# Attention rows by transposes of the product with v, summed on VectorE and scaled on GpSimd

**Profiler page.** The page is one execution under the profiler, slowest core; times in us unless marked ns, Lnnn a source line. Parts: engine busy times, 40 slices in busy tenths (PEclk is TensorE's granted clock), DMA queues, the critical chain, the costliest instruction groups (busy, mean ns, idle before and its releaser), DMA issues. The chain is left out here.

```text
span 5498.2 us, 75548 instructions
## 1 busy us (share of the span) xinstructions
PE 4866.1 (89%) x23936; PEld 3653.1 (66%) x23936; DVE 4503.7 (82%) x7803; ACT 3602.5 (66%) x7666; POOL 2448.2 (45%) x1540
## 2 busy tenths in 40 slices
PE   7999899999999996776777779989898989898987
PEld 6888788888888885555555545555555655565655
DVE  4333588888888885677776789999999999999998
ACT  3333577777777774223232248888888888888887
POOL 1000000000000002344333448898989898989897
PEclk9999999999999998888888889999999999999999
DMA  5665433333333332232322234444444444444443
GB/s 191 208 212 194 134 93 93 92 89 86 88 93 93 92 89 84 88 115 97 112 94 92 79 118 133 146 140 147 137 149 140 146 140 146 137 152 137 149 137 122
DMA packets 471612, 684.72 MB, mean 125 GB/s; under 512 B 99889, under 2 KB 230961, under 8 KB 471218
## 3 DMA queue, kind: packets, MB, share of 16 engines
q1 hardware_dynamic: 471218, 679.89, 39.8%
HBM read 478.43 MB, written 201.33 MB: 124 GB/s over the span
## 5 line engine op out<-in xcount | busy, mean ns | idle before, releaser
L1615 PE MATMUL p_bank<-p_g_h,p_win 128*128 128x512 f32 (+1 forms) x3328 | 1419.8, 427 | 96.3 <-DVE p_total L1525 84.0
L1615 PE MATMUL p_bank<-p_g_l,p_win 128*128 128x512 f32 (+1 forms) x3328 | 1318.6, 396 | 0.0
L1354 POOL TENSOR_TENSOR p_total<-p_total,p_bent 128x512 f32<-128x512 f32 x800 | 1147.2, 1444 | 213.0 <-ACT p_bent L1419 213.0
L1615 PEld LDWEIGHTS p_bank<-p_g_h,p_win 128*128 128x128 f32 (+1 forms) x3328 | 631.8, 190 | 462.3 <-issue 278.3
L605 DVE TENSOR_REDUCE p_nmax<-p_score 128x1 f32<-128x1024 f32 x512 | 627.2, 1225 | 165.7 <-PE p_score L484 165.6
L1344 POOL TENSOR_TENSOR p_g_l<-p_full,p_g_h 128x512 fp32r<-128x512 f32 (+1 forms) x416 | 710.1, 1707 | 89.6 <-ACT p_g_h L1386 77.1
L572 ACT ACTIVATE p_e_h<-p_turned 128x512 fp32r<-128x512 f32 x1024 | 556.6, 597 | 291.0 <-PE p_turned L496 290.8
L1615 PEld LDWEIGHTS p_bank<-p_g_l,p_win 128*128 128x128 f32 (+1 forms) x3328 | 634.6, 191 | 100.4
L855 POOL MEMSET p_ident<- 128x128 f32 x1 | 0.2, 205 | 1525.4 <-POOLq L362 1525.4
L612 DVE TENSOR_TENSOR p_e_l<-p_turned,p_e_h 128x512 fp32r<-128x512 f32 x1024 | 655.9, 682 | 10.7 <-ACT p_e_h L572 2.1
L562 ACT ACTIVATE p_expd<-p_score,p_nmax 128x1024 f32<-128x1024 f32 x512 | 574.1, 1121 | 11.0 <-DVE p_nmax L605 11.0
(11 more groups left out here) (196 smaller groups left out, 8480.5 us busy)
## 6 DMA issues: line engine op xcount, KB each, us to landing
p_win<-chosen SPq DMA_DIRECT2D x416, 256.0 KB, 2.8
p_win<-chosen SPq DMA_DIRECT2D x416, 192.0 KB, 3.1
p_f_win<-feat_rows SPq DMA_DIRECT2D x208, 256.0 KB, 3.7
p_f_win<-feat_rows SPq DMA_DIRECT2D x208, 192.0 KB, 4.1
p_x_tok<-in_x SPq DMA_DIRECT2D x16, 2048.0 KB, 10.9
qk_hi<-p_qk_out SPq DMA_DIRECT2D x64, 512.0 KB, 2.7
qk_lo<-p_qk_out SPq DMA_DIRECT2D x64, 512.0 KB, 3.6
v_split<-p_v_out SPq DMA_DIRECT2D x64, 512.0 KB, 3.2
```

What stands on the lines that cost most here:

```text
L1354: pool.tensor_tensor(row, row, bent[:, g, j - 1, :], ALU.add).then_inc(pool_added, 1)
L1615: ins = pe.matmul(bank[:, g, j, :], win[rows, v % 2, c, t * P:(t + 1) * P], gg[rows, v % 2, c, :], start=c == 0 and part == 0, stop=c == 1 ...
```

**Timings so far.**

| | before |
|---|---|
| median of 3 runs | 5500.44 us (5495.53 to 5500.95) |
| profiled execution, its time / its span | 5499.97 us / 5498.2 us |
| TensorE matmul (PE) busy | 4866.1 us (89%) |
| VectorE (DVE) busy | 4503.7 us (82%) |
| ScalarE (ACT) busy | 3602.5 us (66%) |
| GpSimd (POOL) busy | 2448.2 us (45%) |

**Task.**

```python
q, k, v = jnp.split(jnp.einsum('bhwc,cd->bhwd', x, w_qkv), 3, axis=-1)   # then to heads (b, 8, 64, 1024)
sim = jnp.einsum('bndi,bndj->bnij', q * SCALE, k)
attn = jax.nn.softmax(sim, axis=-1)
out = jnp.einsum('bnij,bndj->bnid', attn, v)
```

**Modification.**

`to_rows` now transposes the four 128x128 blocks of `o_sb` with the plain identity into all 512 columns of `row_ps`, instead of multiplying them with `twice` into 256. It is called right behind the transposes of its step, ahead of the product with v. VectorE's `finish` adds the two halves of each block (64 elements apart) with a `tensor_reduce` from PSUM into a new tile `folded` and takes the reciprocal; GpSimd multiplies the two into `res`. `twice` is dropped, and a semaphore `fold_done` is new.

```diff
         ident = sb("ident", [P, P], F32)
-        twice = sb("twice", [P, D], F32)
...
+        folded = sb("folded", [P, 2, 4, D], F32)
...
         def _(pool):
...
+            def scale(g, h):
+                n = 2 * g + h
+                pool.wait_ge(fold_done, n + 1)
+                pool.wait_ge(rinv_done, n + 1)
+                pool.wait_ge(stored[h], 16 + 16 * g)
+                pool.tensor_tensor(res[:, h], folded[:, h],
+                                   rinv[:, h, :].unsqueeze(2).to_broadcast([P, 4, D]), ALU.mult).then_inc(res_done, 1)
+
+            for g in range(G):
+                scale(g, 0)
+                scale(g, 1)
...
             def to_rows(g, h):
                 n = 2 * g + h
                 pe.wait_ge(o_copied, 1 + n + 1)
-                pe.wait_ge(res_done, n + 1)
+                if n > 0:
+                    pe.wait_ge(fold_done, n)
                 for i in range(4):
-                    ins = pe.matmul(row_ps[:, i * D:(i + 1) * D], o_sb[:, h, i * P:(i + 1) * P], twice[:],
-                                    start=True, stop=True)
+                    ins = pe.transpose(row_ps[:, i * P:(i + 1) * P], o_sb[:, h, i * P:(i + 1) * P], ident[:])
                 ins.then_inc(rows_full, 1)
...
                         turn(g, k, s)
                         early = first and k == 0
+                        if s == 0 and not early:
+                            to_rows(g - 1, 0)
+                        if s == 4 and not early:
+                            to_rows(g - 1, 1)
                         if s < 4:
                             if not early:
                                 av(g - 1, 1 - k, 1, s)
                         else:
                             av(g, k, 0, s - 4)
-                        if s == 0 and not early:
-                            to_rows(g - 1, 0)
-                        if s == 4 and not early:
-                            to_rows(g - 1, 1)
...
             def finish(g, k, h):
                 n = 2 * g + h
+                halves = row_ps[:].rearrange("p (t a d) -> p t a d", a=2, d=D)
                 dve.wait_ge(rows_full, n + 1)
+                if g > 0:
+                    dve.wait_ge(res_done, n - 1)
+                dve.tensor_reduce(folded[:, h], halves.rearrange("p t a d -> p t d a"), AX.X, ALU.add
+                                  ).then_inc(fold_done, 1)
                 dve.reciprocal(rinv[:, h, :], rows[:, k, 4 * h:4 * h + 4]).then_inc(rinv_done, 1)
-                dve.wait_ge(rinv_done, n + 1)
-                dve.wait_ge(stored[h], 16 + 16 * g)
-                dve.tensor_tensor(res[:, h], row_ps[:, 0:4 * D].rearrange("p (t d) -> p t d", d=D),
-                                  rinv[:, h, :].unsqueeze(2).to_broadcast([P, 4, D]), ALU.mult).then_inc(res_done, 1)
```

More of the change, by code:

```diff
@@ L404, in attention_phase @@
         rinv_done = sem("rinv_done")
+        fold_done = sem("fold_done")
         res_done = sem("res_done")
@@ L418, in _ @@
             pool.memset(ident[:], 0.0).then_inc(consts, 1)
-            pool.memset(twice[:], 0.0).then_inc(consts, 1)
-            pool.wait_ge(consts, 2)
+            pool.wait_ge(consts, 1)
             pool.affine_select(out=ident[:], in_=ident[:], compare_op=ALU.not_equal, fill=1.0, base=0,
                                pattern=[[-1, P]], channel_multiplier=1).then_inc(consts, 1)
[L423 to L427, removed]
+            def scale(g, h):
[8 more added lines that the diff above has]
+                scale(g, 1)
         @block.sync
@@ L443, in store @@
             def store(g, h, k):
-                sp.wait_ge(res_done, 1 + 2 * g + h + 1)
+                sp.wait_ge(res_done, 2 * g + h + 1)
                 sp.dma_start(attended[bass.ds(g, 1), h * HALF:(h + 1) * HALF, :].rearrange("o (t p) d -> p (o t) d", p=P),
@@ L538, in pair @@
                             av(g, k, 0, s - 4)
-                        if s == 0 and not early:
-                            to_rows(g - 1, 0)
-                        if s == 4 and not early:
-                            to_rows(g - 1, 1)
-            pe.wait_ge(consts, 5)
+            pe.wait_ge(consts, 2)
             pe.wait_ge(zeroed, 1)
@@ L641, in _ @@
             dve.sem_inc(lo_done, 2)
-            dve.sem_inc(res_done, 1)
             maximum(0, 0)
```

**After the run.** Change in run time: -1.1%.

| | before | after |
|---|---|---|
| median | 5500.24 us (5495.53 to 5500.95) | 5440.3 us (5435.21 to 5444.76) |
| ratio after / before | | 0.9894, 95% interval 0.9882 to 0.9905 |
| profiled execution, its time / its span | 5499.97 / 5498.2 us | 5438.83 / 5436.8 us |
| PE busy, matmul records | 4866.1 us, 23936 | 4807.7 us, 23424 |
| DVE busy | 4503.7 us | 4498.9 us |

What follows compares the result with a forecast made beforehand. The prediction took TensorE to bound the attention stage: 0.92 us removed less 0.43 added is 0.49, times 128 is 63 us, less 2 us for slips and tail, giving 5439 us, range 5428 to 5464 us.

Steps and rivals of the forecast that it cites:

- TensorE bounds the stage, so what it saves is saved: Attention stage: TensorE busy 200.00 of 200 us, VectorE 176.40; the net 63 us saved lies all on the path.
- The row products and the switch behind them cost 0.92 us: Attention stage: step with row products lasts 3.62 us, next one without 2.70, so products and switch cost 0.92 us.
- Four more transposes cost 0.43 us, net 0.49: TensorE, behind a step's eight transposes: each further one 0.108 us, four 0.43; net 0.49 us, 128 times, 63 us.
- The sum takes VectorE about 0.65 us: VectorE: sum over 512 elements replaces the 0.425 us scaling; estimated about 0.65 us from the 1.225 us maximum over 1024.
- VectorE gets 0.2 to 0.3 us more in each step with rows and slips by some 0.2: VectorE, every fourth step: 0.2 to 0.3 us more against 0.34 us idle per step; may slip 0.2, catching up later.
- the 2 us taken off for slips and tail: Whole kernel: 2 us deducted from the forecast saving for VectorE's slips and the longer tail.
- GpSimd scales, and no one but the store waits: Attention stage: GpSimd, idle there before, scales 256 elements; only the store waits for it.
- Slower if the sum in pairs, 64 elements apart, took about 2 us: VectorE: four steps would last about 11.95 us, now 11.74; 26 us more, 5526 us; chance of slower 0.04.

**Why the prediction was right, and where its steps were off.**

The cause: TensorE, which bounds the attention stage (busy 200.00 of 200 us before and after), spends 0.45 us on each of 128 sets of rows instead of 0.90, because four fp32 products show as eight passes (matmul records) of 0.11 us and four transposes as four. That is 58 us of 5500; 60 were measured, with a 95% interval of about 52 to 65. With the products before put into the rounded fp32r type, one pass each, and neither a transpose nor work moved to GpSimd, the kernel took 5448.94 us beside 5501.81, and its trace is 56.5 us shorter from the first row product to the last, against 57.4 for the change. So fewer passes alone bring nearly all of it. With products of 128 columns instead of 64, in eight passes, it took 5501.13 us, so columns bring none.

- "TensorE bounds the stage, so what it saves is saved": right. Of 61 us between the profiled spans 57 lie in the attention stage, where TensorE's busy time falls by 58 us and VectorE's stays (1323 and 1322 us).
- "The row products and the switch behind them cost 0.92 us": the sum is nearly right, 0.90 us on average over the stage, but no switch to pay shows. With nothing changed but the products moved ahead of the product with v, the kernel took 5500.66 us, and the changed kernel with its transposes moved behind that product 5441.04 us. The 0.08 us that seems lost behind short passes is gained by the pass before. A pair of neighbouring records doesn't show a price; the distance from one step to the next does.
- "Four more transposes cost 0.43 us, net 0.49": on average over the stage the step with rows took 3.166 us against 3.617, and the four transposes cost 0.45 us. The net is 0.45 us, the term 0.04 us too large, half of it in the products and half in the transposes: 63 us for 58.
- "The sum takes VectorE about 0.65 us": it took 0.680. The Trainium skill, VectorE: DVE Perf Modes, section on the perf-mode tier table, lists `tensor_reduce` at its basic rate for every kind of operand. The trace is in keeping with that: from the sum over 512 elements to the maximum over 1024 the time goes from 0.680 to 1.221 us, 1.06 ns for each further element. The two differ in operation and outputs too, and no run sums neighbouring elements, so what the distance of 64 costs by itself is not shown.
- "VectorE gets 0.2 to 0.3 us more in each step with rows and slips by some 0.2": wrong in size. From the sum to the next maximum it took 0.68 us; before, from the reciprocal to the end of the scaling, 0.64 us (1005.70 to 1006.34), since the scaling came behind the reciprocal, and now the reciprocal runs in the tail of the sum with nobody behind it on VectorE. The maximum starts 0.05 us after the scores end in the step with rows and 0.03 us in the next, so there was hardly a slip to take off. That the forecast of 5439 us came within 2 us of the 5440.3 measured is in part luck: the 2 us taken off for slips and tail made up for part of the 5 us by which the net was too large, and the rest is within the scatter of the runs.
- "GpSimd scales, and no one but the store waits": right, but it was told as harmless, and it carries weight. With the scaling put on VectorE behind the sum, the kernel took 5454.19 us, 14 us more than the change: 1.20 us instead of 0.68 from the sum to the next maximum make the low parts late, and the transposes that overwrite what they read take 0.92 us instead of 0.79. VectorE's average idle time (0.25 us per step) didn't absorb it, since TensorE needs the first low part 3.1 us after the sum begins (1006.63 to 1009.77 in that trace), little more than one step later.
- "Slower if the sum in pairs, 64 elements apart, took about 2 us": it took 0.68.

**What to carry to other kernels.**

Where TensorE is the bound, count its records: here an fp32 product of 64 or 128 columns shows two passes, an fp32 transpose or an fp32r product one, and each pass with its own weights costs the same 0.11 us at 64 and at 128 columns. Work that a transposition leaves undone (a sum, a scaling) can go to engines with idle time, but an engine on whose work TensorE waits a step later can take only what fits before that wait, not what its average idle time offers. Price a piece of TensorE work from the distance between equal points of two steps, not from the gaps of neighbouring records.

**What the runs showed of the hardware.**

- Passes, each with its own load of weights, follow each other at about 0.11 us at a granted clock of 1.00, as fp32 products of 64 and of 128 columns, as fp32r products of 64 and as fp32 transposes of 128; only the number of passes counted. The Trainium skill, TensorE: Matmul & The Clock Gate, section LDWEIGHTS, puts a load of weights at about its columns divided by 1.2 in ns, which for 128 columns is an estimate of 107 ns. The spacing here agrees with that; that the load is what sets it is not shown, since no run varied the columns of the weights.
- GpSimd's multiplication of 256 fp32 elements took 0.613 us, VectorE's 0.43 us when the scaling was put there, so GpSimd's took 1.4 times as long. The Trainium skill, GPSIMD Engine Reference, section on engine selection, says about twice as slow for two inputs; at this size the measured ratio is smaller.
